# A mixture-of-experts decoder kernel: where the optional expert slots stand, the last slot's second pass in two token halves, and who waits for the last sums

## The diff under test

Three things are changed. (1) The guarded slots no longer form a loop of their own behind the certain ones. One loop has two rounds with only a guarded slot, and a second one has 13 rounds, each with a guarded slot ahead of a certain one; the guard is `j < more`, and the slot's number is kept in a register of each engine. With 19 slots, three of the 15 guards are taken, in the first three rounds; 12 are skipped, one ahead of each of the last 12 certain slots. (2) In the last slot, the second gate and up pass is made for tokens 0 to 255 (PSUM banks 2 and 3) and then for tokens 256 to 511 (banks 0 and 1), so 48 matmuls of 256 columns stand for 24 of 512; SiLU, the product and the split into high and low parts are done by halves too, and the down pass of the first two token tiles waits only for the first half. (3) The wait for the last scatters moves from the Pool queue to SyncE.

```diff
--- before.py
+++ after.py
@@ -854,6 +854,9 @@
         def bank_chunks(bank):
             return PS[:, bank].rearrange("p (c n) -> p c n", c=DC)
 
+        def half(n):
+            return slice(n * SLOT // 2, (n + 1) * SLOT // 2)
+
         def tile_columns(i):
             return slice((i % SLOT_T) * P, (i % SLOT_T + 1) * P)
 
@@ -863,8 +866,25 @@
         def expert_of(eng, slot):
             return eng.value_load(ES[0:1, bass.ds(slot, 1)], min_val=0, max_val=NE - 1)
 
-        def last_slot(eng):
-            return eng.value_load(MORE[0:1, 0:1], min_val=0, max_val=NSLOT - NFULL) + (NFULL - 1)
+        def more_slots(eng):
+            return eng.value_load(MORE[0:1, 0:1], min_val=0, max_val=NSLOT - NFULL)
+
+        def middle_slots(eng, body, more):
+
+            position = eng.alloc_register("position")
+            eng.reg_mov(position, 2)
+
+            def one():
+                body(eng.snap(position, min_val=2, max_val=NSLOT - 2))
+                eng.reg_add(position, position, 1)
+
+            with eng.Fori(0, NSLOT - 2 * NFULL + 3) as j:
+                with eng.If(j < more):
+                    one()
+            with eng.Fori(NSLOT - 2 * NFULL + 3, NSLOT - NFULL) as j:
+                with eng.If(j < more):
+                    one()
+                one()
 
         with nc.Block() as block_:
             @block_.sync
@@ -904,7 +924,8 @@
                 e = expert_of(sp, 0)
                 for part in range(NPART):
                     load_part(e, part)
-                last = last_slot(sp)
+                more = more_slots(sp)
+                last = more + (NFULL - 1)
                 e = expert_of(sp, 1)
                 next_part(e, 0, 0)
                 for g in range(NG - 1):
@@ -916,11 +937,8 @@
                 store_group(NG - 1)
                 for part in range(1, NPART):
                     next_part(e, 1, part)
-                with sp.Fori(2, NFULL - 1) as s:
-                    next_slot(s)
-                with sp.Fori(NFULL - 1, NSLOT - 1) as s:
-                    with sp.If(s < last):
-                        next_slot(s)
+                middle_slots(sp, next_slot, more)
+                wait_apart(sp, add_out, 16 * SLOT_T * (last + 1))
                 sp.wait_ge(x3_out, 16 * NT)
 
             @block_.gpsimd
@@ -991,22 +1009,18 @@
                 hid_lo(NG - 1, 0)
                 hidden(NG - 1, 1)
                 hid_lo(NG - 1, 1)
-                last = last_slot(pool)
+                more = more_slots(pool)
+                last = more + (NFULL - 1)
                 weights(0)
                 gathers(1)
                 weights(1)
                 gathers(2)
                 wait_apart(pool, x3_out, 16 * NT)
                 scatters(0, first=True)
-                with pool.Fori(2, NFULL - 1) as s:
-                    body(s)
-                with pool.Fori(NFULL - 1, NSLOT - 1) as s:
-                    with pool.If(s < last):
-                        body(s)
+                middle_slots(pool, body, more)
                 weights(last)
                 scatters(last - 1)
                 scatters(last)
-                wait_apart(pool, add_out, 16 * SLOT_T * (last + 1))
 
             @block_.scalar
             def _(act):
@@ -1022,18 +1036,18 @@
                     act.wait_ge(t4_ps, i + 1)
                     act.activation(xT(i // SLOT_T, 0)[:, :, tile_columns(i)], bank_chunks(6 + i % 2), ACT.Copy).then_inc(xT_hi, 1)
 
-                def silu(n, c):
-                    act.wait_ge(gu_ps5, IC * n + c + 1)
-                    act.activation(sg5[c][:], PS[:, 2 * c], ACT.Silu).then_inc(silu5, 1)
+                def silu(n, c, part=0, tokens=slice(0, SLOT)):
+                    act.wait_ge(gu_ps5, IC * n + c + part + 1)
+                    act.activation(sg5[c][:, tokens], PS[:, 0 if part else 2 * c, tokens], ACT.Silu).then_inc(silu5, 1)
 
                 def up(g, c):
                     if g > 0:
                         wait_apart(act, h_lo5, IC * (g - 1) + c + 1)
                     act.activation(hh5[c][:], PS[:, 2 * c + 1], ACT.Copy).then_inc(up5, 1)
 
-                def hid_hi(n, c):
-                    act.wait_ge(hh_done5, IC * n + c + 1)
-                    act.activation(hTh5[:, c], hh5[c][:], ACT.Copy).then_inc(h_hi5, 1)
+                def hid_hi(n, c, part=0, tokens=slice(0, SLOT)):
+                    act.wait_ge(hh_done5, IC * n + c + part + 1)
+                    act.activation(hTh5[:, c, tokens], hh5[c][:, tokens], ACT.Copy).then_inc(h_hi5, 1)
 
                 def y_shared_out(g, t):
                     act.wait_ge(y_ps5, SLOT_T * g + t + 1)
@@ -1098,21 +1112,19 @@
                     x_hi(0, d)
                 hid_hi(NG - 1, 1)
                 act.wait_ge(es_done, 2)
-                last = last_slot(act)
+                more = more_slots(act)
+                last = more + (NFULL - 1)
                 w_hi(0, 1)
                 silu(NG, 0)
                 for t in range(SLOT_T):
                     y_shared_out(NG - 1, t)
                 next_parts(0)
                 body(1)
-                with act.Fori(2, NFULL - 1) as s:
-                    body(s)
-                with act.Fori(NFULL - 1, NSLOT - 1) as s:
-                    with act.If(s < last):
-                        body(s)
+                middle_slots(act, body, more)
                 body(last, final=True)
-                silu(last + NG, 1)
-                hid_hi(last + NG, 1)
+                for n in range(2):
+                    silu(last + NG, 1, n, half(n))
+                    hid_hi(last + NG, 1, n, half(n))
                 for t in range(SLOT_T):
                     y_out(last, t)
 
@@ -1143,11 +1155,11 @@
                         mm = pe.matmul(o, xT(i // SLOT_T, 1)[:, c, tile_columns(i)], both, start=False, stop=(c == DC - 1))
                     mm.then_inc(rt_ps, 1)
 
-                def gate_up5(n, c, d, xh, xl):
+                def gate_up5(n, c, d, xh, xl, tokens=slice(0, SLOT), banks=None):
                     for m in range(2):
                         col = slice(m * P, (m + 1) * P)
-                        mm = three_pass(pe, PS[:, 2 * c + m], gu_block(wh, c, d)[:, col], gu_block(wl, c, d)[:, col],
-                                        xh[:, d], xl[:, d], d == 0, d == DC - 1)
+                        mm = three_pass(pe, PS[:, (2 * c if banks is None else banks) + m, tokens], gu_block(wh, c, d)[:, col], gu_block(wl, c, d)[:, col],
+                                        xh[:, d, tokens], xl[:, d, tokens], d == 0, d == DC - 1)
                     if d == DC - 1:
                         mm.then_inc(gu_ps5, 1)
 
@@ -1211,9 +1223,17 @@
                         pe.wait_ge(w_lo5, NPART * s)
                     for t in range(SLOT_T):
                         down5(s - 1 + NG, t)
-                    for d in range(DC):
-                        slot_gate_up(s, 1, d)
-                        if not final:
+                    if final:
+                        pe.wait_ge(w_lo5, NPART * s + 2)
+                        pe.wait_ge(hh_done5, IC * (s + NG))
+                        for n in range(2):
+                            if n == 1:
+                                pe.wait_ge(hh_done5, IC * (s + NG) + 1)
+                            for d in range(DC):
+                                gate_up5(s + NG, 1, d, xTh5, xTl5, half(n), banks=(2, 0)[n])
+                    else:
+                        for d in range(DC):
+                            slot_gate_up(s, 1, d)
                             x_transposed(s + 1, d)
 
                 t3(0)
@@ -1247,17 +1267,16 @@
                 for d in range(DC):
                     x_transposed(0, d)
                 pe.wait_ge(es_done, 2)
-                last = last_slot(pe)
+                more = more_slots(pe)
+                last = more + (NFULL - 1)
                 body(0)
                 body(1)
-                with pe.Fori(2, NFULL - 1) as s:
-                    body(s)
-                with pe.Fori(NFULL - 1, NSLOT - 1) as s:
-                    with pe.If(s < last):
-                        body(s)
+                middle_slots(pe, body, more)
                 body(last, final=True)
                 pe.wait_ge(w_lo5, NPART * (last + 1))
                 for t in range(SLOT_T):
+                    if t == SLOT_T // 2:
+                        pe.wait_ge(h_lo5, IC * (last + NG + 1) + 1)
                     down5(last + NG, t)
 
             @block_.vector
@@ -1429,14 +1448,16 @@
                     dve.wait_ge(xT_hi5, DC * s + d + 1)
                     dve.tensor_tensor(xTl5[:, d], PS[:, 4 + d % 2], xTh5[:, d].bitcast(F32), ALU.subtract).then_inc(xT_lo5, 1)
 
-                def hidden(s, c):
+                def hidden(s, c, part=0, tokens=slice(0, SLOT)):
                     wait_apart(dve, h_lo5, IC * (s + NG) + c - 1)
-                    dve.wait_ge(silu5, IC * (s + NG) + c + 1)
```

(27 more changed lines are left out.)

## What the kernel has to compute

```python
w, sel = _route(x, gate_weight, expert_bias)      # 4 of 16 experts for each token, from 2 of 4 groups
cw = (one_hot(sel, 16) * w[..., None]).sum(1)
def body(acc, inp):
    g, u, d, we = inp                             # g, u: 256 x 512, d: 512 x 256
    y = silu(x @ g.T) * (x @ u.T) @ d.T
    return (acc + we[:, None] * y, None)
out, _ = scan(body, zeros_like(x), (gate_proj, up_proj, down_proj, cw.T))
shared = silu(x @ shared_gate.T) * (x @ shared_up.T) @ shared_down.T
return x + out + shared                           # x here: the residual for the sum, its layer norm for the products
```

## Baseline

| | |
|---|---|
| time, median of 3 executions | 975.39 us (970.62 to 976.74) |
| time of the profiled execution | 976.79 us |
| its span in the trace | 975.0 us |
| TensorE matmul (PE) busy | 894.4 us, 92% of the span |
| TensorE weight load (PEld) busy | 740.1 us, 76% |
| VectorE (DVE) busy | 589.2 us, 60% |
| ScalarE (ACT) busy | 375.1 us, 38% |
| GpSimd (POOL) busy | 390.5 us, 40% |
| indirect scatters with add, on the Pool queue | 76 (four for each of 19 slots), 1650 ns each |
| mean granted TensorE clock | 0.935 of full speed |

### One profiled run, no edit

One profiled execution on the slowest core, in us unless ns is written; L12 is line 12 of the kernel. 1 busy time (PEld: TensorE's weight loads), 2 busy tenths in 40 slices (PEclk: granted clock), 3 DMA queues, 4 the chain that ended last, 5 costly groups with the idle time before them and its releaser, 6 DMA issues.

```text
span 975.0 us, 14263 instructions
## 1 busy us (share of the span) xinstructions
PE 894.4 (92%) x4332; PEld 740.1 (76%) x4332; DVE 589.2 (60%) x927; ACT 375.1 (38%) x601; POOL 390.5 (40%) x385
## 2 busy tenths in 40 slices
PE   4999999999779999958999979999999999999973
PEld 4888888888557777748987758778777777877762
DVE  5556666665459999995678964454445435444420
ACT  4222332222034433323322234555455555546421
POOL 2300000000126666643323243565665666566522
PEclk9999999999979999985579989999999999999977
DMA  9300000000017443302100154898888888888824
GB/s 322 121 2 1 0 0 0 0 0 11 23 50 206 153 118 108 110 18 77 77 23 19 52 196 144 229 190 207 202 179 196 202 197 190 204 204 179 194 25 62
DMA packets 49342, 109.39 MB, mean 112 GB/s; under 512 B 8800, under 2 KB 9312, under 8 KB 49184
## 3 DMA queue, kind: packets, MB, share of 16 engines
q0 software_dynamic: 17024, 40.48, 22.2%
q1 hardware_dynamic: 32288, 68.55, 21.7%
HBM read 78.35 MB, written 30.65 MB: 112 GB/s over the span
## 4 chain that ended last, share of the span: by engine, by line
PE 35%; DVE 7%; issue 6%; ACT 4%; POOL 1%; DMA 1%; ACTq 0%; DVEq 0%; POOLq 0%
PE PS L184 9%; PE PS L186 9%; PE PS L185 9%; PE PS L1196 2%; ACT wh L1044 2%; DVE C_rounded L1406 2%; DVE y_rounded L1430 1%; PE PS L1134 1%; PE PS L1125 1%; PE PS L1143 1%; ACT hTh L1036 1%; DVE wl L1425 1%; PE PS L1142 1%; DVE Tz_rounded L1403 1%; DMA xg<-xs_d,idx 1%
## 5 line engine op out<-in xcount | busy, mean ns | idle before, releaser
L969 POOL DMA_INDIRECT out_y<-QY,idy x76 | 125.4, 1650 | 60.8 <-ACT QY L1055 45.4
L184 PE MATMUL PS<-y_rounded,wh 128*128 128x512 f32 x336 | 141.7, 422 | 7.7 <-issue 7.7
L186 PE MATMUL PS<-y_rounded,wl 128*128 128x512 f32 x336 | 134.6, 401 | 0.0
L185 PE MATMUL PS<-y_rounded,wh 128*128 128x512 f32 x336 | 134.1, 399 | 0.0
L952 POOL DMA_INDIRECT xg<-xs_d,idx x76 | 85.3, 1123 | 35.2 <-issue 18.2
L1439 DVE TENSOR_TENSOR hTl<-hh,hTh 128x512 fp32r<-128x512 f32 x38 | 26.3, 692 | 118.8 <-ACT hTh L1036 118.8
L195 PE MATMUL PS<-prod,Tz 128*128 128x288 f32 x320 | 83.9, 419 | 4.2 <-DVE term L718 4.2
L246 POOL TENSOR_SCALAR var_eps<-mean_var 128x2 f32<-128x2 f32 x16 | 3.5, 218 | 203.2 <-DVE mean_var L349 203.2
L195 PE MATMUL PS<-qER,Tz 128*128 128x288 f32 x320 | 82.6, 414 | 0.8 <-ACT QY L310 0.8
L195 PEld LDWEIGHTS PS<-prod,Tz 128*128 128x128 f32 x320 | 62.9, 197 | 23.0 <-DVE term L718 5.0
L184 PEld LDWEIGHTS PS<-y_rounded,wh 128*128 128x128 f32 x336 | 65.2, 194 | 19.8 <-issue 8.2
(11 more groups left out here) (205 smaller groups left out, 1944.5 us busy)
## 6 DMA issues: line engine op xcount, KB each, us to landing
ws<-in_gu_w SPq DMA_DIRECT2D x38, 512.0 KB, 5.6
ws<-in_dn_w SPq DMA_DIRECT2D x20, 512.0 KB, 5.6
C<-in_ctx SPq DMA_DIRECT2D x32, 256.0 KB, 2.6
Tz<-kpad_d SPq DMA_DIRECT2D x32, 256.0 KB, 3.1
xs_d<-xn SPq DMA_DIRECT2D x16, 256.0 KB, 2.0
out_y<-X SPq DMA_DIRECT2D x16, 256.0 KB, 6.7
X<-in_x SPq DMA_DIRECT2D x1, 3072.0 KB, 20.9
xg<-xs_d,idx POOLq DMA_INDIRECT x76, 4.4
```

Source lines behind the costliest of these rows:

```text
L184: pe.matmul(out_, lh, rh, start=first, stop=False)
L185: pe.matmul(out_, lh, rl, start=False, stop=False)
L186: return pe.matmul(out_, ll, rh, start=False, stop=last)
L969: nc.gpsimd.indirect_dma_start(out=out, out_offset=bass.IndirectOffsetOnAxis(ap=idy[:, t:t + 1], axis=0), in_=yo[:, t], in_offset=None, co ...
```

## Expected

TensorE was taken to bound the expert slots. Skips and clock gave -6.4 - 3 + 1 = -8.4 us, the last slot -2.5 us, SyncE's wait perhaps -0.5 us: about -11.5 us, to 964 us, range 957 to 970.

## Timing with the edit

New time over old: 0.9843, so faster.

The changed kernel takes 960.91 us (median of 4 executions, 958.53 to 961.54) against 976.07 us before (970.62 to 976.89): a ratio of 0.9843, 95% interval 0.9810 to 0.9876, so 15.2 us or 1.6% less. The span of the profiled execution is 959.3 us against 975.0, 15.7 us less.

What follows compares the result with a forecast made beforehand.

Steps and rivals of the forecast that it cites:

- The run of skips: Ahead of the last slot: 12 skipped rounds hold every engine on its instruction stream; spreading them removes this, -6.4 us.
- the lower clock behind it: In the last slot TensorE resumes at a granted clock of 0.67, losing about 3 us more on 27 matmuls.
- the cap on the halves: Last slot's first output copy must wait until the previous slot's sums land, limiting the gain to 2.1 us.
- the gap: Engines' stand ahead of the last slot, put at 6.37 us, 0.53 us for each of 12 skips.
- the price of the spread skips: Skips between two bodies are mostly hidden; some 0.1 us of each may show, 1 us in all.
- the moved wait: Kernel's end: SyncE's wait for the last scatters gains perhaps another 0.5 us.
- The halves of the last slot's second pass: Last slot: TensorE goes on without waiting for SiLU, product and split, nearly 3 us there, 2.1 us on the path.
- The strongest way to the other side: Skips in mid-stream cost 1.5 us each, 18 us in against 12 out: 981 us; slower by over 1%: chance 0.05.

## Looking back

### Why the time fell by 15 us, and where the prediction had its sizes wrong

The forecast was 964 us out of a sum of about -11.5 us; 960.91 us were measured, -15.2 us, inside the range of 957 to 970 us. The run of skips as the main cause, the lower clock behind it and the cap on the halves were the right mechanisms. Three sizes were off, the gap, the price of the spread skips and the moved wait, all three to the same side, so that the gain was larger than forecast, and the last of them stood there without a mechanism.

**The main cause is the run of skipped rounds ahead of the last slot.** Twelve rounds of a guarded loop, none of which did anything, held TensorE for 7.7 us, and then it worked at the lower clock (a mean of 0.67 of full speed in 9 us). With these loops put back alone into the changed kernel the gap was 7.71 us and the time 969.7 us; with six skips left it was 3.23 us and 966.3 us; with none, no gap and 960.7 us. So by the medians this part is worth 8.8 us of the 15.2. In the traces before and after it is 10.6 us: 7.7 us of gap and 2.9 us of clock. The prediction had 8.4 us for it, 6.4 and 3 less 1 for the spread skips. That lies near the 8.8 us, but the trace has other terms: a larger gap, and nothing for the spread skips. What failed in the gap is the price of a skip. It divided the 6.37 us of "issue" in the chain of waits by 12 and had 0.53 us. But 6.37 us is only what the chain shows behind the last vector instruction. TensorE's own wait is 7.73 us, and the skips had begun before it. TensorE's timeline in the kernel before, at this wait:

```profile
923.93 0.60 PE L1196 MATMUL PS<-ident,xg 128*128 128x128 f32 x4
932.26 0.79 PE L184 MATMUL PS<-y_rounded,wh 128*128 128x512 f32 x1 [7.73 <-issue]
932.85 0.63 PE L185 MATMUL PS<-y_rounded,wh 128*128 128x512 f32 x1
933.27 0.63 PE L186 MATMUL PS<-y_rounded,wl 128*128 128x512 f32 x1
933.70 0.63 PE L184 MATMUL PS<-y_rounded,wh 128*128 128x512 f32 x1
```

The source lines of the guard, from 923 us on, and of the loop itself (operation of TensorE's queue, count, ns min/median/max, first and last start us):

```profile
L1256 PEldq COMPARE_BRANCH  x12: 214/214/216, 923.2 to 931.4; - x12
```

```profile
L1255 PEldq FUSED_REGOPS  x15: 35/35/46, 866.2 to 931.3; - x15
L1255 PEldq ALU_OP  x15: 32/36/36, 884.8 to 931.7; - x15
L1255 PEldq COMPARE_BRANCH  x15: 86/218/223, 884.9 to 931.8; - x15
```

Twelve guards in (931.4 - 923.2)/11 = 0.745 us each, of which 0.214 us is the jump over the slot, 0.218 us the jump back and 0.07 us registers; the other 0.24 us stand in no record. The slope between the kernels with 12 and 6 skips says the same, 0.747 us.

**That a skip in the middle of the stream costs nothing was forecast nearly right**: 1 us in all was allowed, and none was found. Fourteen slots took 264.92 us with twelve skips spread among them and 264.88 us in the kernel before. The reason is visible in the changed kernel. The skip ahead of its last certain slot:

```profile
L885 PEldq COMPARE_BRANCH  x1: 214/214/214, 903.4 to 903.4; - x1
```

and TensorE's matmuls around it:

```profile
904.02 0.39 PE L186 MATMUL PS<-y_rounded,wl 128*128 128x512 f32 x1
904.25 0.60 PE L1208 MATMUL PS<-ident,xg 128*128 128x128 f32 x4
904.61 0.48 PE L184 MATMUL PS<-y_rounded,wh 128*128 128x512 f32 x1
```

The queue jumps over the guarded slot at 903.4 us, while the matmuls of the slot before still have 1.2 us to run; the next slot's first one starts at 904.61 us, 0.36 us behind the transposes, as within a slot. That lead of 1.2 us is what a gap is shortened by (12 x 0.745 - 7.71 = 1.2 us, and 6 x 0.745 - 3.23 = 1.2 us). One skip of 0.75 us fits into it, twelve in a row do not. The Trainium skill, "Advanced Engine Details and Errata", section "Engine Queue Depths", gives TensorE's queue a depth of 64, with the remark that tiling complicates it, and those of ScalarE, VectorE and GpSimd a depth of 8. The trace agrees in so far as TensorE's queue is ahead of its matmuls, by 1.2 us here; how many instructions stood in it, no run shows. The same page, section "Control Flow Timing", puts a compare-and-branch at about 108 ns; here a taken one on TensorE's queue took 214 ns, and the measurement decides.

**The clock's part** was forecast at 3 us and is 2.9 us for a gap of 7.7 us (10.6 us in all). The rows above show it: behind the gap the matmuls start 0.43 us apart, and they do so until 938 us, against 0.23 us ahead of the gap. With the two loops put back alone it was 2.5 us. With six skips left the clock was 0.59 in the first 4 us behind the gap of 3.2 us, then 1.00; from ScalarE's last rounding of hidden values ahead of the gap to the first scatter behind it the trace has 20.6 us, against 15.6 us without skips, and less the gap about 1.7 us are left. So the shorter gap, too, was followed by the lower clock.

**The halves of the last slot's second pass** were counted with 2.1 us and some clock on top. The last slot's first output copy must also wait until the sums of the slot before, written by its scatters, have landed, and that was taken as the cap. The cap was the right idea, and it bound: the first output copy of the changed kernel waits 2.88 us for that DMA and starts 0.1 us after it has landed. With the pass whole again the kernel took 962.5 us, 1.6 us more. In the traces before and after, the stretch from the first scatter of the slot before the last to the kernel's last scatter is 1.3 us shorter (20.83 and 19.49 us). That is at the low end, as the landing came 6.70 us after the start of the scatter in this execution (937.89 to 944.59 us) and 5.95 us in the one before (949.28 to 955.23 us). In the four other kernels that have the halves the landing took 5.7 to 6.0 us and the stretch 18.5 to 18.8 us; with the pass whole it was 20.86 us. So the halves are worth 1.3 to 2.4 us, and the cap of 2.1 us lies in that. The clock's gain on top is small: the scatters of the last two slots follow each other each 1.85 to 1.88 us, but for the last slot's second one, which came 2.01 us behind the first in the kernel before and 2.45 us with the pass whole, since TensorE was late with its product.

**SyncE's wait** was the term sized worst: "perhaps another -0.5 us", without a reason given, and 3 us were found. With the wait back on the Pool queue the kernel took 964.3 us against 960.9. Where a wait stands makes a difference if something else stands behind it in the same queue: Pool's drain at the block's end took 4.64 us once the sums had landed, and with the wait on SyncE the drain begins before they have and is over 1.6 us after SyncE's wait. From the start of the last scatter to the end of the span it is 10.5 us in the kernel before, 10.3 us with Pool's wait put back and 7.3 to 7.6 us in the five kernels with SyncE's. Whether the drain's end is tied to the last scatter's issue or to its landing is open: in these five both distances are alike (7.0 to 7.3 us and 1.5 to 1.7 us).

Put back one at a time, the three parts cost 8.8, 1.6 and 3.4 us by the medians, 13.8 us together, against 15.2 us for the whole; in the two traces they are 10.6, 1.3 and 3.0 us. By times alone only the skips' part is clear of the noise: with them put back the ratio to the kernel before is 0.9919 to 0.9964, against 0.9810 to 0.9876, while for the halves (0.9842 to 0.9914) and the wait (0.9854 to 0.9915) the intervals overlap. These two parts rest on the traces.

The strongest way to the other side, spread skips of 1.5 us each with their instructions fetched anew, did not happen: the kernel with the twelve skips and the one without any lie 0.2 us apart.

### What to carry to other kernels

Rounds of a guarded loop that do nothing are not free: here each took TensorE's queue 0.75 us, and it cost nothing only where it hid behind work that was already queued. So a loop of optional rounds can cost by its bound and not by its count; spread such rounds between certain ones. Read the price of such a run from the queue's own instructions (first and last start, divided by the rounds), not from the "issue" that is left in the chain. At the kernel's end, look for a queue with a long drain; put the wait for the last DMA on one that has nothing left to do, and leave the other free to begin its drain.

### What was not expected of the hardware

A drain of the Pool queue behind indirect DMAs took 4.64 us where it began after they had landed (4641 and 4637 ns in two kernels), while ScalarE's took 0.70 us and SyncE's 7 ns in the same block. A taken branch took 214 ns on TensorE's queue, 63 ns on VectorE's and 50 ns on ScalarE's, GpSimd's and SyncE's. In the kernel before the guards of the run followed each other each 0.745 us on TensorE's queue, 0.54 us on VectorE's (925.6 to 931.5 us) and 0.44 us on ScalarE's (924.9 to 929.7 us), so that TensorE, the engine that bounds the kernel, is also the one on which a skip is dearest.
